# Moving attention work between the steps of a recurrence: late scores, image products, the values' projection and input rows

**Profile.** The page is one execution under the profiler, slowest core; times in us unless marked ns, Lnnn a source line. Parts: engine busy times, 40 slices in busy tenths (PEclk is TensorE's granted clock), DMA queues, the critical chain, the costliest instruction groups (busy, mean ns, idle before and its releaser), DMA issues.

```text
span 2400.7 us, 138967 instructions
## 1 busy us (share of the span) xinstructions
PE 2091.7 (87%) x59472; PEld 1641.0 (68%) x59472; DVE 1663.7 (69%) x14520; ACT 1020.1 (42%) x4931; POOL 2.0 (0%) x5
## 2 busy tenths in 40 slices
PE   6888888888888889888998888888888888898888
PEld 4555677767777777767777666666666766776666
DVE  5777566667777777777777777777777777776343
ACT  2333234444444444444444444444444444444223
POOL 0000000000000000000000000000000000000000
PEclk9999899999999999999999999999999999999899
DMA  4011000000000000000000000000000000000000
GB/s 167 30 48 39 29 4 13 4 13 6 6 13 4 13 8 13 4 13 8 4 13 4 13 8 13 4 13 4 8 13 4 13 8 4 4 4 8 1 1 6
DMA packets 10105, 35.03 MB, mean 15 GB/s; under 512 B 1414, under 2 KB 4358, under 8 KB 9099
## 3 DMA queue, kind: packets, MB, share of 16 engines
q1 hardware_dynamic: 9484, 26.13, 3.0%
HBM read 16.16 MB, written 9.96 MB: 11 GB/s over the span
## 4 chain that ended last, share of the span: by engine, by line
PE 61%; DVE 29%; ACT 6%; issue 4%; DMA 0%; SPq 0%; DVEq 0%
PE gates_ps L313 31%; DVE gates_t L919 11%; ACT tanh_oc L754 6%; DVE state L921 5%; DVE h_ring L927 5%; DVE products L909 4%; PE gates_o_ps L322 4%; PE misc_ps L515 3%; PE scores_ps L376 3%; PE scores_ps L363 3%; PE scores_ps L351 2%; PE misc_ps L516 2%; DVE mx L897 2%; PE misc_ps L531 1%; PE misc_ps L532 1%
## 5 line engine op out<-in xcount | busy, mean ns | idle before, releaser
L313 PE MATMUL gates_ps<-Wh,h_ring 128*2 128x96 f32 (+1 forms) x32768 | 878.8, 248 | 270.8 <-DVE h_ring L927 263.9
L313 PEld LDWEIGHTS gates_ps<-Wh,h_ring 128*2 128x2 f32 (+1 forms) x32768 | 647.7, 97 | 462.4 <-DVE h_ring L927 421.4
L746 ACT ACTIVATE state<-gates_t 128x6 f32<-128x6 f32 x2048 | 387.1, 213 | 1030.6 <-DVE gates_t L919 1030.1
L919 DVE STREAM_TRANSPOSE gates_t<-gates_ps 128x96 f32<-128x96 f32 x2048 | 459.2, 262 | 479.5 <-PE gates_ps L313 476.2
L754 ACT ACTIVATE tanh_oc<-state 128x4 f32<-128x4 f32 x2048 | 381.7, 205 | 161.6 <-DVE state L909 161.6
L909 DVE CUSTOM_DVE_ANT_1 products<-state 128x4 f32<-128x4 f32 x4096 | 423.9, 160 | 0.0
L322 PE MATMUL gates_o_ps<-Wh,h_ring 128*2 128x64 f32 (+3 forms) x16384 | 417.7, 220 | 0.0
L927 DVE SCALAR_TENSOR_TENSOR h_ring<-tanh_oc 128x2 f32<-128x2 f32 x2048 | 329.5, 161 | 113.4
L909 DVE DVE_READ_ACCUMULATOR2_ANT state<- 128x1 f32 x4096 | 339.4, 83 | 0.0
L322 PEld LDWEIGHTS gates_o_ps<-Wh,h_ring 128*2 128x2 f32 (+3 forms) x16384 | 320.8, 98 | 0.2
L921 DVE STREAM_TRANSPOSE state<-gates_o_ps 128x64 f32<-128x64 f32 x1024 | 252.9, 247 | 0.8
(11 more groups left out here) (134 smaller groups left out, 1533.8 us busy)
## 6 DMA issues: line engine op xcount, KB each, us to landing
gate_inputs<-PT SPq DMA_DIRECT2D x15, 512.0 KB, 3.5
xp_st<-gate_inputs SPq DMA_DIRECT2D x15, 512.0 KB, 3.9
out<-out_rows SPq DMA_DIRECT2D x16, 128.0 KB, 1.8
xT<-x_t SPq DMA_DIRECT2D x1, 1664.0 KB
kv_all<-wx SPq DMA_DIRECT2D x1, 1024.0 KB, 4.9
Wh<-wh SPq DMA_DIRECT2D x1, 1024.0 KB, 9.7
Wqk<-w_qk SPq DMA_DIRECT2D x1, 1024.0 KB
kv_all<-b_x SPq DMA_DIRECT2D x1, 512.0 KB, 7.0
```

The lines of the kernel that those rows point to most:

```text
L313: last = mm(gp[b][LANES * j:LANES * j + BATCH * (st + 1), 0:IFG], lhsT, rhs[:, at:at + IFG], start=start, stop=stop, skip_group_check=True ...
L746: nc.scalar.activation(gates[:, b, :, 0:O_AT].rearrange("p r g -> p g r"), Tsb[b][:, :].rearrange("p (g r) -> p g r", g=O_AT)[:, :, BATCH ...
L919: v.transpose(Tsb[b][:, :], gp[b][:, 0:IFG]).then_inc(ifg_done[b], 1)
```

**Timings so far.**

| | us |
|---|---|
| median of 3 runs | 2407.46 (2405.67 to 2411.56) |
| the profiled execution, its own time | 2402.43 |
| its span | 2400.7 |
| TensorE matmul busy | 2091.7 (87%) |
| VectorE busy | 1663.7 (69%) |
| ScalarE busy | 1020.1 (42%) |
| TensorE waiting for the hidden state (VectorE, line 927) | 263.9, in 512 waits |
| granted TensorE clock, mean | 0.989 of full speed |

**Computes.**

```python
def step(carry, xp_t):
    prev_h, prev_c = carry
    h_bar = xp_t + prev_h @ Wh
    i = sigmoid(h_bar[:, 0:H]); f = sigmoid(h_bar[:, H:2*H])
    o = sigmoid(h_bar[:, 2*H:3*H]); g = tanh(h_bar[:, 3*H:4*H])
    next_c = f * prev_c + i * g
    next_h = o * tanh(next_c)
    return (next_h, next_c), next_h
x = x + scan(step, x @ Wx + b)
q, k, v = split(x[:, :1023] @ c_attn_w + c_attn_b)
k = concat([img @ uk_w.T + uk_b, k]); v = concat([img @ uv_w.T + uv_b, v])
scores = where(causal, q @ k.T / 4, -1e4) + mask
x = x + softmax(scores) @ v @ c_proj_w + c_proj_b
```

**Change tried.** The late exact scores (`scores_t` for blocks 4 and up) all move behind the gates of step 0 of the next group; before, two blocks of them stood at step 15, and any others at step 0. Their exponentials go to steps 0 to 3. The values' projection and its copy move from step 5 to step 13. The eight image products, all at step 0 of the first group of block 1 before, go one by one to steps 8 to 15 of the last group of block 0. The rows of the first half group (`X1`) are added at step 11 instead of 7. The warming products (`keep_warm`) at step 13 go, and with up to four blocks one comes at step 5.

```diff
--- before.py
+++ after.py
@@ -200,7 +200,8 @@
 
 
             first = not inner(n)
-            names = (["q", "k", "img1", "v"] + ["init"] * first) * new + ["pv", "sel", "spread", "proj"] * old + ["img2"] * new
+            names = ((["q", "k", "img1"] + ["init"] * first) * new + ["pv", "sel", "spread"] * old + ["v"] * new
+                     + ["proj"] * old + ["img2"] * new)
             before = 9 * tiles_before(ph, n) + (ph - 1) + inner(n) - 4 * (not (ph == 1 and first))
             return before + names.index(name)
 
@@ -424,19 +425,15 @@
 
                     wait(pe, misc_free, misc_use(ph, n, new, old, name))
 
-                def image_products():
-
-                    pe.wait_ge(loaded, 16 * len(REST))
-                    pe.wait_ge(masks_made, 1)
-                    for i, (w, bias) in enumerate(((Wuk, Buk), (Wuv, Buv))):
-                        for tile in range(TILES):
-                            at = (i * TILES + tile) * BATCH
-                            o = misc[:, at:at + BATCH]
-                            for k in range(KT):
-                                mm(o, w[:, k, tile, :], condT[:, k, :], start=k == 0, stop=False, skip_group_check=True)
-                            last = mm(o, bias[:, tile, :], ones_mask[0:1, 0, 0:BATCH], start=False, stop=True,
-                                      skip_group_check=True)
-                    last.then_inc(img_mm, 1)
+                def image_product(i):
+
+                    half, tile = divmod(i, TILES)
+                    w, bias = ((Wuk, Buk), (Wuv, Buv))[half]
+                    o = misc[:, i * BATCH:(i + 1) * BATCH]
+                    for k in range(KT):
+                        mm(o, w[:, k, tile, :], condT[:, k, :], start=k == 0, stop=False, skip_group_check=True)
+                    return mm(o, bias[:, tile, :], ones_mask[0:1, 0, 0:BATCH], start=False, stop=True,
+                              skip_group_check=True)
 
                 def scores_for_max(half, heads):
 
@@ -451,14 +448,16 @@
                 def fillers(st):
 
                     if B > CHUNK:
-                        return int(st in (1, 13))
-                    return int(st in (0, 1, 8, 9, 13, 14, 15) or (B <= 2 and st in (11, 12)))
+                        return int(st == 1)
+                    return int(st in (0, 1, 5, 8, 9, 14, 15) or (B <= 2 and st in (11, 12)))
 
                 def keep_warm():
 
-                    bank = S[1 if st in (8, 9) else 0]
-                    if st in (11, 12, 13):
+                    bank = S[{5: 3, 8: 1, 9: 1}.get(st, 0)]
+                    if st in (11, 12):
                         pe.wait_ge(exp_done[0], QUADS * T + 1)
+                    if st == 5:
+                        wait_scores_read(pe, ph, n, QUADS - 1)
                     if st == 1 and Bold > CHUNK:
                         pe.wait_ge(exp_done[1], QUADS * (late_tiles_before(ph, n) - 1) + 1)
                     mm(bank[:, P:2 * P], ident[:, :], tri[:, :], start=True, stop=True, skip_group_check=True)
@@ -478,19 +477,26 @@
                         output_gates(st, h[1], Wh[:, 1], False, True).then_inc(o_ready, 1)
 
                     first = ph == 1 and not inner(n)
-                    if first and st == 0:
-                        image_products()
+                    if ph == 0 and n == BODIES - 1 and st >= STEPS - KT * TILES:
+                        i = st - STEPS + KT * TILES
+                        if i == 0:
+                            pe.wait_ge(loaded, 16 * len(REST))
+                            pe.wait_ge(masks_made, 1)
+                        last = image_product(i)
+                        if i == KT * TILES - 1:
+                            last.then_inc(img_mm, 1)
                     if first and st in (7, 8):
 
                         pe.wait_ge(img_made, st - 6)
-                        open_misc("img2")
+                        open_misc("v")
                         for tile in range(TILES):
                             last = mm(misc[0:QUADS, tile * P:(tile + 1) * P], VIMG_T[:, (st - 7) * TILES + tile, :],
                                       ident[:, :], start=True, stop=True, skip_group_check=True)
                         last.then_inc(img_mm, 1)
-                    if st == 0 and old and Bold > CHUNK + 2:
-
-                        scores_t(last_tile, range(CHUNK + 2, Bold), Bold)
+                    if st == 0 and old and Bold > CHUNK:
+
+                        pe.wait_ge(exp_done[0], QUADS * T)
+                        scores_t(last_tile, range(CHUNK, Bold), Bold)
                     if ph == 0 and 2 * n + 1 + st // 8 < CHUNKS:
 
                         i, k = divmod(st, KT)
@@ -525,12 +531,6 @@
                         scores_for_max(0, (0, 1) if st == 4 else last_two[st])
                     if new and st in (6, 7, 8) and B > CHUNK:
                         scores_for_max(1, {6: (0, 1), 7: (2,), 8: (3,)}[st])
-                    if st == 5 and new:
-                        open_misc("v")
-                        for k in range(KT):
-                            mm(misc[:, 0:P], X1[cur][:, k, n // TILES, :], Wv[:, k, n % TILES, :], start=k == 0, stop=False)
-                        mm(misc[:, 0:P], ones_mask[0:1, 0, 0:BLOCK], Bv[:, n % TILES, :], start=False,
-                           stop=True).then_inc(misc_ready, 1)
                     if st == 6 and new and not inner(n):
                         open_misc("init")
                         for b in range(BATCH):
@@ -569,6 +569,14 @@
                     if st == 11 and old:
                         open_misc("spread")
                         spread_reciprocals()
+                    if st == 13 and new:
+                        open_misc("v")
+                        if first:
+                            pe.wait_ge(img_made, 3)
+                        for k in range(KT):
+                            mm(misc[:, 0:P], X1[cur][:, k, n // TILES, :], Wv[:, k, n % TILES, :], start=k == 0, stop=False)
+                        mm(misc[:, 0:P], ones_mask[0:1, 0, 0:BLOCK], Bv[:, n % TILES, :], start=False,
+                           stop=True).then_inc(misc_ready, 1)
                     if st == 14 and old:
                         open_misc("proj")
                         tile = (n - 1) % TILES if inner(n) else TILES - 1
@@ -578,9 +586,6 @@
                         if first:
                             pe.wait_ge(img_made, 3)
                         image_scores(n)
-                    if new and st == 15 and B > CHUNK:
-                        pe.wait_ge(exp_done[0], QUADS * (T + 1))
-                        scores_t(n, range(CHUNK, min(CHUNK + 2, B)), B)
                     for _ in range(fillers(st) if lstm and new else 0):
                         keep_warm()
 
@@ -763,10 +768,8 @@
                         nc.scalar.activation(img[:, :, :].rearrange("p i (b t) -> p i t b", b=BATCH),
                                              misc[:, 0:2 * BODIES].rearrange("p (i t b) -> p i t b", i=2, b=BATCH),
                                              ACT.Copy).then_inc(img_copied, 1)
-                    if old and Bold > CHUNK:
-                        j = st + (Bold <= CHUNK + 2)
-                        if j < QUADS:
-                            exp(CHUNK, j, Bold, QUADS * (late_tiles_before(ph, n) - 1) + j + 1)
+                    if old and Bold > CHUNK and st < QUADS:
+                        exp(CHUNK, st, Bold, QUADS * (late_tiles_before(ph, n) - 1) + st + 1)
                     if st == 2 and new:
                         act.wait_ge(misc_ready, misc_use(ph, n, new, old, "q") + 1)
                         nc.scalar.activation(q_r[:, :], misc[:, 0:BLOCK], ACT.Copy, scale=SCALE)
@@ -789,8 +792,6 @@
                     first_exp = 10 + (B > 2)
                     if first_exp <= st < first_exp + QUADS and new:
                         exp(0, st - first_exp, B, QUADS * T + st - first_exp + 1)
-                    if st == 15 and new and CHUNK < B <= CHUNK + 2:
-                        exp(CHUNK, 0, B, QUADS * late_tiles_before(ph, n) + 1)
                     if st == 15 and new:
                         act.wait_ge(misc_ready, misc_use(ph, n, new, old, "img2") + 1)
                         nc.scalar.activation(PTi[:, :], misc[0:QUADS, 0:BLOCK], ACT.Exp).then_inc(misc_free, 1)
@@ -978,7 +979,7 @@
                         wait(dve, out_stored[cur], 16 * BATCH * ((ph - 1) // 2))
                         v.tensor_tensor(OUT[cur][:, :, :], misc[:, :].rearrange("p (b f) -> p b f", b=BATCH),
                                         bp[:, :].unsqueeze(1).to_broadcast([P, BATCH, D]), ALU.add).then_inc(misc_free, 1)
-                    if lstm and st in (7, 15):
+                    if lstm and st in (11, 15):
 
                         half = int(st == 15)
                         at = t + half * STEPS // 2
```

**Outcome.** The kernel now needs 1.1% less time.

The changed kernel took 2382.98 us (median of 4 runs, 2368.92 to 2389.95) against 2407.57 us for the kernel before (2405.67 to 2411.56): ratio 0.9888, 95% interval 0.9841 to 0.9936. The four runs of the kernel before lie within 6 us, those of the changed one within 21 us, and these line up by the mean granted clock of TensorE: 2368.92 us at 0.992, 2380.35 at 0.986, 2385.61 at 0.984, 2389.95 at 0.981.

The account below looks back on a forecast made before the run. The recurrence was taken to bound the kernel, each step's gate products waiting for the hidden state. Terms 10 + 8.5 - 2 + 7.5 + 3 = 27, less about 1, gave 26 us: 2381 us, range 2371 to 2394.

Parts of the forecast that it names:

- The values' projection from step 5 to step 13: Step 5 overflows by 0.42 us; at step 13 the projection fits, so 24 groups (5 to 7 blocks) gain 10 us.
- The late scores from step 15 to step 0: Step 15, floor near 2.2 us, gives back 8.5 us; step 0 with seven blocks gives back 2 us of it.
- The image products one by one: One per step in steps 8 to 15 nearly fits; perhaps 1.5 us returns, gain about 7.5 us.
- The row additions moved to step 11: VectorE's additions leave a step already late from maxima: 0.1 us per late group, 3 us with four blocks' share.
- The tail: Later scores in the tail take about 1 us off the summed gain of 27.
- The strongest way to slower: ScalarE, waiting for the values, delays the next tanh 0.8 us in 56 groups: 45 us, ending at 2426; slower given 0.03.

**Why the prediction was right, and what it missed.**

The kernel became 1.1% faster because work left steps that were too full for steps that had room: values' projection, late scores and image products. Where the clock held, the three blocks with late scores went from 832.2 to 809.2 us, and with the image products alone moved the kernel took 9.8 us less. The prediction said 2381 us by a sum of 26; the median came to 2383, 24.6 less than before, and in a later session to 26.7 less (2374.66 against 2401.38). That the number is so close is in part luck, as two misses cancel: the moves in the three late blocks were worth 23.0 us where its terms for them add up to 19.5, and the clock, which it left out, took some back, 18.3 us there in the profiled run, the longest of its four.

- **The values' projection from step 5 to step 13, said to give 10 us:** the steps show it, 2.48 to 2.06 us in 24 groups. The step of the forecast that failed is the silent one, that a step freed of work costs nothing. With this move alone the kernel took 2400.5 us against 2401.4, nothing won, at a mean clock of 0.981 to 0.988. With one warming product at step 5 added to it, it took 2392.3 us, 8.5 less than the kernel before. In the changed kernel's profile four groups ran steps 6 to 8 at half clock, about 4.4 us each, and the same three blocks took 827.5 us there and 809.2 in a run of it without such groups. One product at step 5 in the changed kernel brought four runs of it from a spread of 12.6 us to 0.9, at 2372.1 us; the medians, 2374.7 and 2372.1, differ by less than that spread. So the cost of the emptied step is shown by the kernel with this move alone, without and with the product: 0.9 us won against 8.5, each beside the kernel before, so 7.6 us.
- **The late scores from step 15 to step 0, said to give 8.5 and cost 2:** the mechanism is right, two sizes were off. The floor of step 15 was set at 2.2 us and is 2.13, and with five, six and seven blocks it gave 0.43, 0.65 and 0.32 us where 0.25, 0.57 and 0.25 had been put: 8 x (0.43 + 0.65 + 0.32) = 11 us. Step 0 with seven blocks takes 0.16 us more, not 0.27 (1.3 us in a gap of 1.05 would have been 0.25), so 1.3 us. With this move alone the kernel took 6.9 us less than before (interval 4.3 to 10.6), and its trace shows 9.3 us in the three late blocks.
- **The image products one by one, said to give 7.5:** alone they gave 9.8 us; between the traces of the kernel before and of the changed one, blocks 0 and 1 gave 6.2. The forecast took their 9.5 us as time that the clock doesn't change and expected about 1.5 us back (which leaves 8.0, not 7.5). But from 289.2 us on they ran at the lower clock before, with the step that held them at 11.8 us. After the change the clock falls among them too: three to six of their steps stretch from about 2.1 to between 3.1 and 4.3 us in the three traces of kernels with the whole change, and blocks 0 and 1 take 537.0 to 540.8 us there, against 547.0 to 551.0 in the four traces with the products in one stretch. Right on the sign, and the size depends on when the clock falls.
- **The row additions moved to step 11, said to give 3:** step 8 went from 2.34 to 2.17 us with six blocks and from 2.50 to 2.33 with seven, 3 us in all. They were not run alone, but with each of the other moves alone step 8 keeps its 2.34 and 2.49 or 2.50 us, so no other move gives this.
- **The tail, said to lose 1:** it didn't. With all 24 late products behind the last step in either kernel, the order there is the same, and from the last step's gate products to the first product with the values it takes 2.84 us before and 2.85 after.
- **The strongest way to slower, ScalarE late for the next tanh by 0.8 us:** it didn't come; after copy and exponential ScalarE still waited 0.21 us for the gates, and step 13 lasts 2.07 us.

Full sum by the traces: 23.0 us in blocks 5 to 7, 6.2 in blocks 0 and 1, about 2 in the tail at a slightly different clock, less 18.3 us lost to the clock in blocks 5 to 7 (827.5 - 809.2) and 0.5 at the start: 12.4, against 12.5 between the two profiled spans. The medians differ by 12.1 us more because the profiled run of the kernel before was 5.1 us under its median and that of the changed one 7.0 us over. That the changed kernel's other runs were shorter by having fewer such stretches fits their mean clocks (0.984 to 0.992 against 0.981) and the one later trace without any; the other runs weren't traced.

The Trainium skill (TensorE: Matmul & The Clock Gate, What's actually happening) says that TensorE's clock is gated to half according to how busy the engine was recently, and that the monitor runs freely, not in step with the kernel. The two levels agree with the 0.50 and 1.00 of this case's windows, and a free-running monitor fits a count of stretches that differs between runs of one kernel; no run here shows the monitor itself. The table in that section of the Trainium skill puts the half rate after an idle window. If that means an unbroken idle stretch, it doesn't fit here: the clock fell when TensorE had been busy for 1.50 of the 2.06 us of the step before, with no gap over 0.57 us in steps 1 to 5, and the measurement decides.

**What to carry to other kernels.**

Moving work out of an overfull step paid by the step's own overflow, which the timeline gives to a hundredth, and the new place was free where its idle time held the work: step 13 took the projection in 2.07 us, while step 0 with seven blocks, too full, gave back 0.16. Then look at what is left behind in the old place. In the one such place here, with a single short product left, a warming product in the idle time gave back 7.6 us; try it, and compare times and mean clocks over enough runs. Take the spread of the kernel before from enough runs too: it was 6 us in 4 runs and 12.8 in 19.

**What was not expected of the hardware.**

The lower clock came after a step 5 with 0.56 us of idle time, while in the kernel before steps 12 to 14 of the late groups, with 0.98, 0.57 and 0.35 us of it, didn't bring it in its trace. The idle time stands in brackets, at the gate products that end it (steps 13 and 14, six blocks, before):

```profile
1747.23 0.86 PE L313 MATMUL gates_ps<-Wh,h_ring 128*28 128x96 f32 x32 [0.98 <-DVE h_ring L927]
...
1749.30 0.87 PE L313 MATMUL gates_ps<-Wh,h_ring 128*30 128x96 f32 x32 [0.57 <-DVE h_ring L927]
```

The same pattern isn't always safe: with the late scores alone moved, one group of block 3, with 0.99 and 0.57 us idle at the same steps, had the lower clock at step 14 (1.3 us). So idle time by itself doesn't tell which steps are in danger. In step 5 the only attention work was one product with 32 rows of operand, and step 4 had two of the kind and a small one for the image key; whether it is this, or the run of such steps, that matters wasn't tried. In the last group of block 0 the clock fell even with a product of 128 rows in each step and TensorE busy for 5.97 of the 6.40 us just ahead of the fall (272.0 to 278.4 us, clock 1.00, with the image products alone moved), so busy time doesn't tell it either. What settles the onset stays open. At the end of block 0 and the start of block 1 it is worth an estimated 5 to 9 us, by what the stretched steps of the changed kernel's two traces took over their length at the full clock.
